# A fused convolution and spectral mixer: the order of ScalarE's copies around the border distances, the place of the third kept product, and the number of TensorE's first dummy products

## The chip, the cores and the metric

The kernel runs on the eight cores of one Trainium2 chip, one image to a core, with no traffic between the cores. The metric is the device time of the slowest core in microseconds. A core has five engines: TensorE (PE in the profile, its weight loads are PEld), VectorE (DVE), ScalarE (ACT), GpSimd (POOL) and SyncE (SP). They run their own instruction lists in order and meet through semaphores. TensorE's clock has two levels, 1.2 and 2.4 GHz.

## The reference, cut to what matters

The first layer turns an image of 64 by 64 pixels and 16 channels into gates; the second is a spectral mixer on the gated image. What this change touches is the first layer's oriented pooling:

```
theta = pi * sigmoid(conv(relu(conv(x, w3, b3)), w1, b1))
for t in range(-4, 5):                       # along (cos, sin) and along (-sin, cos)
    acc += bilinear_sample(x, yy + t * vy, xx + t * vx)     # coordinates clipped at the border
r = relu(conv(concat(tan_feat, nor_feat), wr, br))
w = sigmoid(conv(r, we, be));  x = (alpha_tan + alpha_norm) * x
```

The second layer is a layer norm, a 2D Fourier transform, a pointwise matrix with gelu, the inverse transform, and a residual, then again a layer norm, a 3 by 3 depthwise convolution with gelu, and a residual.

## The kernel before, in words

A core's work is one straight program; the lists of the five engines are written out by hand and nothing is scheduled. Its stages, in time:

1. Start. While the image windows `win` and the weights `front_w` arrive, TensorE multiplies a tile of zeros by itself (`keep_clock`, dummies: nothing reads what they write). Then come the 3 by 3 convolution (three row offsets, four groups of 32 output rows, into `conv_ps`), the angle, and the projection of the image to eight channels per direction, with more dummies between.
2. The turned sums. `TILES` names 19 offsets (a, b). For each, TensorE makes one sum in one PSUM bank: `from_tangent(s)` writes the half from the tangent direction (partitions 0 to 63 as rows), and `from_normal(s - 1)` adds the other half to the sum before it (partitions 64 to 127). The table `TURNED_BANKS` gives each sum its bank, so a bank is used again three, four or five sums later, and TensorE waits until its former sum has been read. ScalarE copies the first twelve (`KEPT`) to SBUF with `keep(s)`; of the last seven, the far ones, VectorE reads the bank itself.
3. The products. VectorE multiplies each of the 19 sums by its weight, in the order of `PRODUCTS`, a kept sum or a far one, whichever the table says. TensorE adds the products up in bank 0 (`folded`), with small setup products in between.
4. The border. Pixels whose sample is clipped get a correction. GpSimd turns the direction along the image's left and right border into distances `side_t`; ScalarE makes nine absolute distances (`side_far`) and one relu over all (`side_h`); GpSimd then makes weights and sums from them (`side_w` to `ends`, lines 488 to 505) and raises `side_done`; TensorE waits for that before it adds `ends` and `side_r` to the same bank as the products.
5. The gates, the norms, the transforms and the depthwise convolution, all unchanged.

The semaphores that matter: `turned_ps` (sum finished), `kept_sb` (copied), `prod_made`, `side_t_made`, `side_far`, `side_h_made`, `side_done`, `win_loaded`. In stage 2 of the kernel before, ScalarE's list goes: kept sums 0 to 4, three border distances, sum 5, three distances, sum 6, three distances, sum 7, the relu, sums 8 to 11.

Of the kernel before, what the change touches and what calls it, by code (L numbers as in the profile page):

```python
# [18 lines left out]
T = LENGTH // 2  # L19
# [29 lines left out]
TURNED_BANKS = [7, 4, 5, 6, 0, 7, 5, 6, 0, 7, 5, 6, 7, 5, 6, 1, 2, 7, 5]  # L49
KEPT = 12  # L50

PRODUCTS = [0, 1, 12, 2, 3, 13, 4, 14, 5, 15, 6, 16, 7, 17, 8, 18, 9, 10, 11]
PROJ_FIRST = 2


PIECES = [(6, 0, 8, 0), (7, 0, 4, 1), (4, 4, 4, 1)]
KEEP_Z = 5
KEEP_START, KEEP_PROJ, KEEP_TURN, KEEP_NEAR, KEEP_PART, KEEP_NORM = 8, 3, 3, 1, (2, 1), ((8, 6, 8), (4, 2, 6))

CHANNEL_OF = [CH * h + 2 * q + c for q in range(4) for h in range(2) for c in range(2)]  # L60

# [188 lines left out]
def oriented_mixer(nc, win_in, img_in, zeros_in, edges_in, front_in, place_in, turn_in, late_in, masks_in, spec_in, out,  # L250
                   front_at, place_at, turn_at, late_at, masks_at, spec_at):
    with ExitStack() as ctx:
# [5 lines left out]
        def S(name):  # L258
            if name not in sems:
                sems[name] = ctx.enter_context(nc.semaphore(name))  # L260
            return sems[name]
# [268 lines left out]
        def _(act):  # L530
# [23 lines left out]
            def minus(j):  # L554
                return place_sb[:, place_at["minus"][1] + j + T:place_at["minus"][1] + j + T + 1]
# [4 lines left out]
            def far(n):  # L560

                act.activation(far_ps[n], tab[:, :, n - 1:, :], ACT.Abs, bias=minus(n)).then_inc(S("far_made"), 1)

            def keep(s):

                act.wait_ge(S("turned_ps"), s + 1)
                copy(kept[:, s, :], turned_ps[s][:, :]).then_inc(S("kept_sb"), 1)
# [3 lines left out]
            def side_far(j0, j1):  # L571

                for j in range(j0, j1):
                    ins = act.activation(side_h[:, T + j, :], along, ACT.Abs, bias=minus(j))  # L574
                ins.then_inc(S("side_far"), 1)
# [4 lines left out]
            act.wait_ge(S("hats_made"), 1)  # L580
            far(3)
            far(4)
            for s in range(1, 5):
                keep(s)
            act.wait_ge(S("side_t_made"), 1)
            side_far(-4, -1)
            keep(5)
            side_far(-1, 2)
            keep(6)
            side_far(2, 5)  # L590
            keep(7)
            act.wait_ge(S("side_far"), 3)
            flat = side_h[:, :, :].rearrange("p j n -> p (j n)")
            act.activation(flat, flat, ACT.Relu, bias=1.0, scale=-1.0).then_inc(S("side_h_made"), 1)  # L594
            for s in range(8, KEPT):
                keep(s)

            act.wait_ge(S("late_loaded"), 32)
            act.wait_ge(S("setup_ps"), 1)
# [55 lines left out]
        def _(v):  # L655
# [110 lines left out]
            v.wait_ge(S("near_w_made"), 3)  # L766
            for s in PRODUCTS:
                a, b = TILES[s]
# [92 lines left out]
        def _(pe):  # L861
# [77 lines left out]
            def folded(n):  # L939

                nonlocal folds
                ins = None
                for _ in range(n):
                    s = 0 if folds == 0 else 1 + PRODUCTS[folds - 1]
                    rows = slice(64 * (folds % 2), 64 * (folds % 2) + 64)
                    pe.wait_ge(S("prod_made"), folds + 1)
                    ins = mm(acc[rows, :], fold, prod[:, s, :], folds < 2, False)
                    folds += 1
                return ins
# [4 lines left out]
            for s, (a, b) in enumerate(TILES):  # L954
# [7 lines left out]
                elif before:  # L962
                    pe.wait_ge(S("prod_made"), 2 + PRODUCTS.index(before[-1]))
                elif turned_ps[s] is bank[5]:
# [13 lines left out]
            folded(10)  # L978
            pe.wait_ge(S("prod_made"), 2 + PRODUCTS.index(16))
            pe.wait_ge(S("late_loaded"), 32)  # L980
# [176 lines left out]
```

## Time and profile before

| what | value |
|---|---|
| time, median of three runs | 101.98 us (101.89 to 102.16) |
| time of the profiled execution | 101.77 us |
| span of its slowest core (core 1), first to last instruction | 100.0 us |
| spans of all eight cores | 93.1 to 100.0 us |
| busy on core 1 | PE 91.6, PEld 60.4, DVE 45.2, ACT 35.8, POOL 32.2 us |
| chain that ended last on core 1 | PE 74%, ACT 9%, DVE 7%, DMA 4% |
| row PEclk of the page, 40 slices of core 1 | 9 in the first 39, 7 in the last |

The time is that of the slowest core and of what lies around its span: 101.77 - 100.0 = 1.77 us in this execution. The page is that of core 1. Rows of other cores come from the same execution. A timeline row gives a start, the time from there to the end of its last instruction, engine, line, operation and tiles, and in brackets how long the engine had been idle and what released it. In these rows one matmul of float32 operands counts as two records (x16 is eight dummies). A row's instructions overlap a little, so that the next row can begin before it ends.

### The profile page before, as it was taken

The page shows a single profiled execution, that of the slowest core. Times are in us where ns is not written, and L with a number is a line of the kernel's source. Part 1 is how long each engine was busy: PE and PEld are TensorE (multiplying, and loading weights), DVE is VectorE, ACT ScalarE, POOL GpSimd, SP SyncE. Part 2 cuts the span into 40 slices and gives each one's busy share as a digit, 9 for nine tenths or more (in the row PEclk, how much of TensorE's full clock was granted, in tenths as well). Part 3 has the DMA queues.
Part 4 walks back from the last instruction along what each step waited for, and adds up shares of the span by engine and source line. Part 5 has one row for each costly group of instructions (what it writes and reads, how often), then busy time and mean ns, then how long its engine had stood idle before and what let it go on. Part 6 is the DMA issues. An engine that isn't in the chain of part 4 may idle for free.

```text
span 100.0 us, 2141 instructions; the slowest of 8 cores (93.1 to 100.0 us)
## 1 busy us (share of the span) xinstructions
PE 91.6 (92%) x896; PEld 60.4 (60%) x896; DVE 45.2 (45%) x114; ACT 35.8 (36%) x77; POOL 32.2 (32%) x58
## 2 busy tenths in 40 slices
PE   5999999999999799999999978996999999899960
PEld 5847989634541354224366677896289989775420
DVE  0000842950998079993000176735209276650210
ACT  5002004407699600002102482635663262642130
POOL 7300002987995999984700022000000000000000
PEclk9999999999999999999999999999999999999997
DMA  1979820013000000000000000000000000000022
GB/s 29 256 179 252 238 92 0 5 24 64 0 7 3 0 0 0 0 7 0 7 0 0 0 0 0 0 7 0 0 7 0 0 7 0 0 7 0 0 52 52
DMA packets 2286, 3.23 MB, mean 32 GB/s; under 512 B 1040, under 2 KB 1424, under 8 KB 2276
## 3 DMA queue, kind: packets, MB, share of 16 engines
q1 hardware_dynamic: 2132, 3.00, 11.9%
q8 instruction: 7, 0.11, 0.5%
q10 hardware_dynamic: 144, 0.09, 0.3%
q14 instruction: 3, 0.02, 0.1%
HBM read 2.81 MB, written 0.28 MB: 31 GB/s over the span
## 4 chain that ended last, share of the span: by engine, by line
PE 74%; ACT 9%; DVE 7%; DMA 4%; issue 2%; SPq 0%; ACTq 0%
PE bank L862 74%; DMA win<-in_win 4%; ACT kept L531 3%; ACT side_h L574 2%; ACT side_h L594 1%; DVE st L812 1%; DVE x L793 1%; DVE st L796 1%; PE bank L1053 1%; DVE kept L822 1%; ACT prod L531 1%; ACT prod L615 1%; ACT st L626 1%; ACT hid L539 0%; DVE st L820 0%
## 5 line engine op out<-in xcount | busy, mean ns | idle before, releaser
L862 PE MATMUL bank<-clock_zeros 128*128 128x128 f32 x120 | 21.1, 331 | 1.0 <-DVE clock_zeros L664 1.0
L862 PEld LDWEIGHTS bank<-clock_zeros 128*128 128x128 f32 x120 | 18.1, 232 | 2.6 <-issue 1.2
L862 PE MATMUL bank<-near_sum,turn_c 64*64 64x512 f32 x60 | 19.2, 619 | 0.2 <-ACT kept L531 0.2
L862 PE MATMUL bank<-near_diff,turn_c 64*64 64x512 f32 x60 | 19.2, 621 | 0.0
L862 PEld LDWEIGHTS bank<-near_sum,turn_c 64*64 64x64 f32 x60 | 6.5, 139 | 9.1 <-issue 7.6
L862 PE MATMUL bank<-near_sum,place_c 64*64 64x512 f32 x16 | 10.4, 769 | 0.7 <-ACT kept L531 0.7
L862 PE MATMUL bank<-projp,turn_c 64*64 64x512 f32 x16 | 10.4, 771 | 0.0
L862 PE MATMUL bank<-prod,place_c 128*64 128x512 f32 x40 | 9.5, 602 | 0.0
L531 ACT ACTIVATE kept<-bank 128x512 f32<-128x512 f32 x12 | 6.9, 593 | 5.2 <-PE bank L862 5.1
L443 POOL TENSOR_TENSOR near_sum<-projp 128x512 f32<-128x512 f32 x3 | 3.8, 1272 | 13.6 <-ACT projp L531 13.6
L779 DVE TENSOR_TENSOR prod<-kept,bank 128x512 f32<-128x512 f32 x12 | 7.8, 677 | 0.0
L862 PE MATMUL bank<-spec_c,prod 128*64 128x64 f32 (+1 forms) x224 | 7.1, 221 | 0.2 <-DVE prod L371 0.2
L531 ACT ACTIVATE prod<-bank 128x256 f32<-128x256 f32 (+1 forms) x10 | 4.3, 429 | 7.8 <-PE bank L862 6.9
L862 PEld LDWEIGHTS bank<-spec_c,prod 128*64 128x64 f32 (+1 forms) x224 | 6.6, 129 | 0.4 <-ACT prod L531 0.3
L862 PEld LDWEIGHTS bank<-near_diff,turn_c 64*64 64x64 f32 x60 | 6.4, 139 | 0.0
L862 PE MATMUL bank<-zT,cw 112*128 112x256 f32 (+1 forms) x18 | 5.7, 459 | 0.1
L862 PEld LDWEIGHTS bank<-prod,place_c 128*64 128x64 f32 x40 | 2.5, 136 | 5.2 <-issue 4.5
L862 PEld LDWEIGHTS bank<-zT,cw 112*128 112x128 f32 x18 | 3.2, 189 | 2.6 <-issue 2.4
L382 DVE COPY prod<-bank 64x256 f32<-64x256 f32 x6 | 2.5, 421 | 4.3 <-PE bank L862 4.2
L784 DVE TENSOR_SCALAR rT<-bank,late_w 128x128 f32<-128x128 f32 x1 | 0.3, 350 | 9.1 <-PE bank L862 9.1
L600 ACT ACTIVATE hb<-bank,late_w 32x128 f32<-32x128 f32 x1 | 0.4, 358 | 11.4 <-PE bank L862 11.4
L862 PEld LDWEIGHTS bank<-front_w,win 96*64 96x64 f32 x64 | 3.7, 223 | 1.3 <-issue 1.3
(168 smaller groups left out, 145.6 us busy)
## 6 DMA issues: line engine op xcount, KB each, us to landing
late_w<-in_late SPq DMA_DIRECT2D x1, 968.0 KB, 6.8
spec_c<-in_spec SPq DMA_DIRECT2D x1, 416.0 KB, 9.1
win<-in_win SPq DMA_DIRECT2D x2, 198.0 KB, 3.6
turn_c<-in_turn SPq DMA_DIRECT2D x1, 256.0 KB, 4.9
img<-in_img SPq DMA_DIRECT2D x1, 256.0 KB, 8.5
out<-prod SPq DMA_DIRECT2D x2, 128.0 KB, 2.3
border<-border_scratch SPq DMA_DIRECT2D x2, 72.0 KB, 2.6
front_w<-in_front ACTq DMA_DIRECT2D x1, 89.0 KB, 3.6
```

Of the source, the lines that this page charges most:

```text
L382: return copy(dst, Z_ps[q][64 * kxh:64 * kxh + 64, :].rearrange("p (n r c i) -> p n r c i", n=8, r=2, i=2)[:, :, ri])
L443: pl.tensor_tensor(near_sum[:, n - 1, :], shifted(n), shifted(-n), ALU.add).then_inc(S("far_added"), 1)
L531: copy = lambda dst, src, **kw: act.activation(dst, src, ACT.Copy, **kw)
L574: ins = act.activation(side_h[:, T + j, :], along, ACT.Abs, bias=minus(j))
L594: act.activation(flat, flat, ACT.Relu, bias=1.0, scale=-1.0).then_inc(S("side_h_made"), 1)
L615: act.activation(tg[:, 32 * h:32 * h + 32, :, :].rearrange("p x s c -> p (x s c)"), gate_ps[h][:, :], ACT.Tanh, scale=0.5).then_inc(S("tg_ ...
L626: act.activation(st[:, 4, :], st[:, 3, :], ACT.Abs_reciprocal_sqrt).then_inc(S(f"ln{i}_root"), 1)
L779: v.tensor_tensor(pixels(prod[:, 1 + s, :]), pixels(turned), by_channel(weight), ALU.mult).then_inc(S("prod_made"), 1)
L793: v.scalar_tensor_tensor(out=x2[:, half, :], in0=sq[:, half, :], scalar=0.5, in1=img[:, half, :], op0=ALU.mult, op1=ALU.mult).then_inc(S(" ...
L796: ins = v.tensor_reduce(st[:, 0, half], x2[:, half, :], AX_X, ALU.add)
L812: v.tensor_reduce(st[:, 2, half], sq[:, half, :], AX_X, ALU.add).then_inc(S(f"ln{i}_square_sum"), 1)
L862: mm = lambda o, l, rhs, start=True, stop=True: pe.matmul(o, l, rhs, start=start, stop=stop, skip_group_check=True)
```

## The change

ScalarE's list: `keep(1)` to `keep(11)` now stand in one loop, and behind them the wait for `side_t`, all nine border distances in one call (so that `side_far` is raised once, not three times), and the relu. `PRODUCTS`: the kept product 2 now stands ahead of the far product 12; nothing else in the table moves. `KEEP_START`: ten first dummies, not eight.

```
-PRODUCTS = [0, 1, 12, 2, 3, 13, 4, 14, 5, 15, 6, 16, 7, 17, 8, 18, 9, 10, 11]
+PRODUCTS = [0, 1, 2, 12, 3, 13, 4, 14, 5, 15, 6, 16, 7, 17, 8, 18, 9, 10, 11]
-KEEP_START, ... = 8, ...
+KEEP_START, ... = 10, ...
@@ ScalarE
-            for s in range(1, 5):
+            for s in range(1, KEPT):
                 keep(s)
             act.wait_ge(S("side_t_made"), 1)
-            side_far(-4, -1)
-            keep(5)
-            side_far(-1, 2)
-            keep(6)
-            side_far(2, 5)
-            keep(7)
-            act.wait_ge(S("side_far"), 3)
+            side_far(-T, T + 1)
+            act.wait_ge(S("side_far"), 1)
             flat = side_h[:, :, :].rearrange("p j n -> p (j n)")
             act.activation(flat, flat, ACT.Relu, bias=1.0, scale=-1.0).then_inc(S("side_h_made"), 1)
-            for s in range(8, KEPT):
-                keep(s)
```

ScalarE, from the second kept sum to the first instruction behind this place, before (`kept` is a copy of a sum, `side_h` on line 574 a distance, on 594 the relu):

```order
L531 ACTIVATE kept<-bank 128x512 x4
L574 ACTIVATE side_h<-side_t,place_c 128x96 x3
L531 ACTIVATE kept<-bank 128x512
L574 ACTIVATE side_h<-side_t,place_c 128x96 x3
L531 ACTIVATE kept<-bank 128x512
L574 ACTIVATE side_h<-side_t,place_c 128x96 x3
L531 ACTIVATE kept<-bank 128x512
L594 ACTIVATE side_h<-side_h 128x864
L531 ACTIVATE kept<-bank 128x512 x4
L600 ACTIVATE hb<-bank,late_w 32x128
```

And ScalarE at the same place now, with the two copies of line 562 ahead of it:

```order
L562 ACTIVATE bank<-tab,place_c 128x128
L531 ACTIVATE kept<-bank 128x512 x11
L574 ACTIVATE side_h<-side_t,place_c 128x96 x9
L589 ACTIVATE side_h<-side_h 128x864
L593 ACTIVATE hb<-bank,late_w 32x128
L594 ACTIVATE mix<-bank,late_w 128x64
```

Nine distances and the relu, which stood between kept sums 4 and 8, now stand behind kept sum 11.

VectorE, the first products, before (a `prod` from `kept` is a near one, from `bank` a far one):

```order
L765 TENSOR_TENSOR bank<-bank,few 128x64
L779 TENSOR_TENSOR prod<-kept,bank 128x512 x2
L779 TENSOR_TENSOR prod<-bank,axis_w 128x512
L779 TENSOR_TENSOR prod<-kept,bank 128x512 x2
L779 TENSOR_TENSOR prod<-bank,weights 128x512
```

And VectorE there now:

```order
L758 TENSOR_TENSOR bank<-bank,few 128x64
L772 TENSOR_TENSOR prod<-kept,bank 128x512 x3
L772 TENSOR_TENSOR prod<-bank,axis_w 128x512
L772 TENSOR_TENSOR prod<-kept,bank 128x512
L772 TENSOR_TENSOR prod<-bank,weights 128x512
```

One near product went from behind the first far one to ahead of it. On TensorE only the count of the first row of dummies is another, ten for eight; GpSimd's and SyncE's lists are the same.

## Rows read from the trace of the kernel before

**Rows 1.** Cores: span, and mean granted TensorE clock (1 is full speed).
```profile
core 0: 93.2 us, clock 1.000
core 1: 100.0 us, clock 0.995
core 2: 93.9 us, clock 0.992
```

**Rows 2.** Timeline of TensorE on core 1: start, duration, operation, idle before.
```profile
1.04 3.78 PE L862 MATMUL bank<-clock_zeros 128*128 128x128 f32 x16 [1.04 <-DVE clock_zeros L664]
5.18 2.79 PE L862 MATMUL bank<-win,front_w 96*32 96x256 f32 x24 [0.35 <-DMA win<-in_win]
...
22.67 1.06 PE L862 MATMUL bank<-near_diff,turn_c 64*64 64x512 f32 x1
...
23.92 0.59 PE L862 MATMUL bank<-near_diff,turn_c 64*64 64x512 f32 x1
...
26.50 0.59 PE L862 MATMUL bank<-near_sum,place_c 64*64 64x512 f32 x1
...
35.26 0.61 PE L862 MATMUL bank<-near_sum,turn_c 64*64 64x512 f32 x1
```

**Rows 3.** Timeline of TensorE on core 0, the convolution.
```profile
4.82 1.88 PE L862 MATMUL bank<-win,front_w 96*32 96x256 f32 x24
```

**Rows 4.** Timeline of TensorE on core 2, the convolution.
```profile
4.80 2.59 PE L862 MATMUL bank<-win,front_w 96*32 96x256 f32 x24
```

**Rows 5.** Timeline of TensorE on core 3, dummies and convolution.
```profile
1.04 3.40 PE L862 MATMUL bank<-clock_zeros 128*128 128x128 f32 x16 [1.04 <-DVE clock_zeros L664]
5.16 1.51 PE L862 MATMUL bank<-win,front_w 96*32 96x256 f32 x24 [0.72 <-DMA win<-in_win]
```

**Rows 6.** Timeline of TensorE on core 6, the convolution.
```profile
5.55 1.51 PE L862 MATMUL bank<-win,front_w 96*32 96x256 f32 x24 [0.73 <-DMA win<-in_win]
```

**Rows 7.** Waits on core 0, 12 to 50 us: total, times, longest.
```profile
PE bank L862 <- ACT kept L531: 1.4, 4, 0.7
```

**Rows 8.** Timeline of TensorE on core 0, turned sums, folds and border.
```profile
18.82 0.59 PE L862 MATMUL bank<-near_sum,place_c 64*64 64x512 f32 x1
...
19.96 0.59 PE L862 MATMUL bank<-projp,turn_c 64*64 64x512 f32 x1
...
26.52 0.61 PE L862 MATMUL bank<-near_sum,place_c 64*64 64x512 f32 x1 [0.69 <-ACT kept L531]
...
26.54 0.64 PE L862 MATMUL bank<-near_sum,turn_c 64*64 64x512 f32 x1
...
28.43 0.61 PE L862 MATMUL bank<-near_sum,turn_c 64*64 64x512 f32 x1
...
34.01 4.51 PE L862 MATMUL bank<-prod,place_c 128*64 128x512 f32 x20
...
44.49 1.09 PE L862 MATMUL bank<-place_c,ends 128*64 128x64 f32 x16
```

**Rows 9.** Timeline of ScalarE on core 0, copies, distances and relu.
```profile
18.46 0.60 ACT L531 ACTIVATE kept<-bank 128x512 f32<-128x512 f32 x1 [0.26 <-PE bank L862]
19.32 0.60 ACT L531 ACTIVATE kept<-bank 128x512 f32<-128x512 f32 x1 [0.26 <-PE bank L862]
20.66 0.91 ACT L574 ACTIVATE side_h<-side_t,place_c 128x96 f32<-128x96 f32 x3 [0.74 <-POOL side_t L466]
...
24.50 0.92 ACT L594 ACTIVATE side_h<-side_h 128x864 f32<-128x864 f32 x1
...
27.70 0.60 ACT L531 ACTIVATE kept<-bank 128x512 f32<-128x512 f32 x1 [0.83 <-PE bank L862]
```

**Rows 10.** Timeline of VectorE on core 0, first far product and last three.
```profile
28.78 0.69 DVE L779 TENSOR_TENSOR prod<-bank,axis_w 128x512 f32<-128x512 f32 x1 [4.00 <-PE bank L862]
...
37.16 1.87 DVE L779 TENSOR_TENSOR prod<-kept,bank 128x512 f32<-128x512 f32 x3
```

**Rows 11.** Timeline of GpSimd on core 0, first and last of the border.
```profile
27.11 2.02 POOL L488 TENSOR_TENSOR side_w<-side_h,side_e 128x864 f32<-128x864 f32 x1
...
38.56 0.62 POOL L505 TENSOR_TENSOR ends<-side_r 64x40 f32<-64x40 f32 x2
```

More of the change, by code:

```diff
@@ L57 @@
 KEEP_Z = 5
-KEEP_START, KEEP_PROJ, KEEP_TURN, KEEP_NEAR, KEEP_PART, KEEP_NORM = 8, 3, 3, 1, (2, 1), ((8, 6, 8), (4, 2, 6))
+KEEP_START, KEEP_PROJ, KEEP_TURN, KEEP_NEAR, KEEP_PART, KEEP_NORM = 10, 3, 3, 1, (2, 1), ((8, 6, 8), (4, 2, 6))
 CHANNEL_OF = [CH * h + 2 * q + c for q in range(4) for h in range(2) for c in range(2)]
```

## The prediction

> **What bounds the kernel now.** I read the cores first, since the time is that of the slowest one. Seven of the eight cores end by 93.9 us and core 1 at 100.0 [rows 1]: what is above 93.9 belongs to one core alone. The reader should look for what that core does otherwise, and then for what all cores share.
>
> The timeline of TensorE on core 1 gives the first answer [rows 2]. Its eight dummies run from 1.04 to 4.82, the windows have not landed, TensorE is idle for 0.35 us, and the convolution then takes 2.79 us. On core 6 the same convolution takes 1.51 us [rows 6]. Matmuls of 512 columns on core 1 show 1.06 us at 22.67 and 0.59 us from 23.92 on [rows 2]. So from 5.18 to about 23.5 us core 1 ran at the lower of the two levels, 1.2 GHz, by its durations; the mean granted clock of 0.995 [rows 1] does not show it, so I go by durations. Before the level rose there, TensorE had been busy with such wide matmuls, where in the stretch ahead it had narrow ones and short dummies.
>
> The other cores show when the rise comes otherwise. On core 2 there is no gap and the convolution takes 2.59 us [rows 4]. A share x of it at the low level gives 2.79x + 1.51(1 - x) = 2.59, x = 0.84, so the level rose at 4.80 + 0.84 x 2.79 = 7.1 us. On core 0, also without a gap, 1.88 us gives x = 0.29 and 5.6 us [rows 3]. On core 3 it rose among the dummies: they take 3.40 us, not 3.78 [rows 2, 5]. Cores 3 and 6 had gaps of 0.72 and 0.73 us and yet a full-speed convolution [rows 5, 6]. Thus the moment varies from core to core, TensorE's idle time ahead of the convolution sometimes costs the rise, and of the cores without a gap shown here none missed it.
>
> The second answer is common to all cores. The waits on core 0 put 1.4 us of TensorE's idle time on ScalarE's copies, in four places [rows 7]. In the timeline, two copies that nothing disturbs begin 0.86 us apart [rows 9], the pace of the sums. Then three border distances take 0.91 us ahead of one copy, three times, and the relu 0.92 [rows 9]; TensorE gets its banks late. VectorE stands still for 4.00 us ahead of the first far product, which stands behind all this [rows 10].
>
> **The change part by part: the copies.** Call T(s) the tangent half of sum s, N(s) the normal half. On core 0, T(6) begins at 18.82 and the smooth pace would put T(12) at 18.82 + 6 x 0.857 = 23.96 (0.857 is the pace of rows 9, 0.86, to one more digit: two passes of the array at two sums for each 0.43 us). In fact T(12) begins at 26.52 and T(14) at 28.43 [rows 8]. With the distances gone from between, ScalarE copies each sum as it comes, 0.60 us against a pace of 0.86. That does not remove every wait. Sums 12, 13 and 14 take the banks of 9, 10 and 11, only three sums back. From the start of N(11) at 26.54 to T(14) at 28.43 lie 1.89 us, which are the sum, its copy and the handover [rows 8]; in the smooth stretch N(6) begins 19.96 - 18.82 = 1.14 us after T(6). So T(12) can't begin before T(9) + 1.14 + 1.89 = T(9) + 3.03, where three paces are 2.57: 0.46 us late, at 24.42. From there N(11) begins with T(12), as in the row at 26.54, and T(14) at 24.44 + 1.89 = 26.33. The gain at T(14) is 28.43 - 26.33 = 2.1 us. Bounds: 1.4 us if only the idle time of rows 7 goes; 2.75 us if the three-back banks cost nothing (23.96 + 2 x 0.857 = 25.68). Nothing here can start TensorE's sums later than before, as every copy of a sum begins earlier. I take 2.1.
>
> **What is late next: the border.** The distances now wait for the last copy. N(11) starts at 24.44; its copy began 1.16 us after it (26.54 to 27.70) [rows 8, 9], so at 25.60, and ends by 26.20. Nine distances at 0.30 each (a third of 0.91) make 2.73, the relu 0.92 [rows 9]: 29.85. GpSimd, which began its border work at 27.11, begins 2.74 later, and ends it not at 39.18 but at 41.92 [rows 11]. TensorE comes to the border at 44.49 before [rows 8] and at 42.39 now. The cover is 0.47 us; if it goes, TensorE waits for whatever is more, and this is the thinnest place of the change. GpSimd's later work, the weights of the mixing and of the last convolution, moves by the same 2.7 us; by the program TensorE uses it only behind the folds, the gates and the first norm. Behind the distances on ScalarE stand the setup copies, which TensorE feeds only after its first ten folds: no wait.
>
> **The third kept product.** VectorE comes to its wait at 28.78 - 4.00 = 24.78 us [rows 10]. The first far sum, finished 1.1 us after N(12) starts with T(13) at 25.28, is there at about 26.4, so one more product of 0.62 us (a third of 1.87) [rows 10] fits ahead of it. From 26.4 on sixteen products follow, to 36.3; before the last ended at 39.03. Is it worth time? The first ten folds begin at 34.01 - 2.1 = 31.9 [rows 8] and want ten products, of which the tenth is done near 30.1 with the new table and 30.7 with the old; later folds come after 36.3. So TensorE waits for VectorE under neither table: 0 us, covered by 1.2 to 1.8 us.
>
> **The ten dummies.** One dummy is 3.78 / 8 = 0.47 us at the low level [rows 2]. Ten end at 1.04 + 4.73 = 5.77 if the level does not rise before. The latest windows landed at 5.55 [rows 6], so on no core shown here would TensorE be idle ahead of the convolution, and core 1 becomes a core without a gap. Price on a core that had none: on core 2 the convolution begins at 5.77, runs low until 7.1 (0.49 of it) and then 0.51 x 1.51 = 0.77, to 7.9, against 7.4 before: 0.5 us later. Core 0 gives 0.5 as well. On core 6 it is 0 to 0.2. If core 1 rises no later than core 2, it ends with it.
>
> **The sum.** Slowest core: 93.9 (core 2) + 0.5 - 2.1 = 92.3 us of span, plus the 1.77 around it: 94.1 us. This stands on the execution of 101.77 us, 0.2 below the median of 101.98; that difference probably lies on a core at the low level, whose windows can land at another moment, and I don't add it.
>
> A page of the Trainium skill speaks against the largest term. "TensorE: Matmul & The Clock Gate", Part 1, says that for modeling the ramp costs under 1% of a typical kernel's span. By it the low stretch is worth at most 1.0 us of 100.0, and the result would be some 99.5 us. The rows disagree: core 1 ends 6.1 us, 6%, behind the next core.
>
> **The rivals.**
> First, a core stays low all the same: windows land later than ten dummies end, or the gap was not the cause. For it: cores 3 and 6 had larger gaps and rose, so a gap alone does not decide. Against: a core without one rose each time. Time: convolution at 5.77, not 5.18, +0.59. On such a core T(6) is at 26.50 and T(14) at 35.26 [rows 2]; without the distances 26.50 + 6 x 0.857 + 0.46 + 1.91 = 34.01, so -1.25. 101.77 + 0.59 - 1.25 = 101.1 us.
>
> Second, the border takes part of the gain: clocks as forecast, but GpSimd ends after 42.39. For it: its cover is 0.47 us. Against: I took the distances long, at the 0.30 us of a group of three that begins after a wait. With a border 1 to 2 us later than reckoned: 94.6 to 95.6 us, say 95.2.
>
> Third, the start of the kernel is worth under 1 us, as a mechanism here: core 1's lag comes from something other than the start, and the dummies give back at most 1.0. 101.77 - 1.0 - 1.25 = 99.5 us. Against it are the doubled durations ahead of 23.5.
>
> Fourth, slower: one core stays low, and its rise comes later than at about 23.5, because the wide sums that went before it begin 0.59 us later. Work at the low level takes 1.06 for 0.59 [rows 2], so each us of delay in the rise costs about 0.45 us. From 101.1 it passes 102.3 once the rise is some 2.7 us later. At 4 us later it is 102.9 us.
>
> **How the numbers follow.** Forecast 0.78, low core 0.10, border 0.07, small start 0.02, slower 0.03. Only differences over 0.3% count as faster or slower, about what this kernel's three runs (101.89 to 102.16) can tell from no change. The forecast's own range is 93.3 to 94.9: the copies' bounds give 94.1 + 0.7 = 94.8 and 94.1 - 0.65 = 93.4, and a rise at another moment moves it by some 0.1. To hold 8 in 10 it reaches into the border's case: 93.2 to 95.5. Faster takes forecast, border and small start, and most of the low core, which ends at 101.1 give or take 0.8: 0.94. Same 0.03, slower 0.03.
>
> **What would show it.** In the profile after: no core above about 92.6 us of span; ten dummies (x20) in 4.7 us or less and no idle time ahead of the convolution; convolutions between 1.5 and 2.2 us; ScalarE's copies 0.86 apart up to sum 11; T(12) and T(14) some 2.1 us earlier against the convolution's end; TensorE idle by waiting for `kept` at sums 12 to 14 alone, under 0.7 us in all; VectorE idle near 1 us ahead of the first far product; no wait of TensorE for GpSimd at the border. The prediction is wrong if a core still shows a convolution of 2.79 us, or if TensorE stands still at `ends`.

## The result, and the profile after

| | before | after |
|---|---|---|
| median | 102.07 us (101.89 to 103.27, four runs) | 93.80 us (93.70 to 93.86, four runs) |
| profiled execution | 101.77 us | 93.70 us |
| spans of its cores | 93.1 to 100.0 us | 91.1 to 91.9 us |

The ratio of the means is 0.917, 95% interval 0.910 to 0.924. By the spans of the cores, what moves the time of the kernel before from run to run is how many of them stay at TensorE's low level and for how long; in one execution of the 23 that ran beside the experiments below none did, and that one took 95.43 us. Another of the 23, of 112.14 us, in which all four cores of one die show granted clocks of 0.83 to 0.96, is a slow state and is left out of the counts below.

The page of the kernel after: the span, the busy times and the chain that ended last.

```profile
span 91.9 us, 2149 instructions; the slowest of 8 cores (91.1 to 91.9 us)
PE 84.3 (92%) x900; PEld 56.3 (61%) x900; DVE 45.2 (49%) x114; ACT 36.6 (40%) x77; POOL 32.3 (35%) x58
PE 81%; DVE 10%; ACT 4%; issue 2%; ACTq 0%
```

On the slowest core TensorE was busy for 91.6 us before; with two more dummies (four more records) it is now busy for 84.3. The chain has lost what it showed of the windows' DMA and of the distances on line 574. All cores now end within 0.8 us of each other, where core 1 stood 6.1 us behind the next [rows 1].

The timeline of TensorE at the start, cores 2, 0 and 5 in this order: dummies and convolution.

```profile
1.04 4.63 PE L855 MATMUL bank<-clock_zeros 128*128 128x128 f32 x20 [1.04 <-DVE clock_zeros L657]
5.60 2.00 PE L855 MATMUL bank<-win,front_w 96*32 96x256 f32 x24
...
5.61 1.51 PE L855 MATMUL bank<-win,front_w 96*32 96x256 f32 x24
...
1.04 4.12 PE L855 MATMUL bank<-clock_zeros 128*128 128x128 f32 x20 [1.04 <-DVE clock_zeros L657]
5.78 1.51 PE L855 MATMUL bank<-win,front_w 96*32 96x256 f32 x24 [0.62 <-DMA win<-in_win]
```

No convolution takes 2.79 us any more [rows 2]. On core 5 the level rose among the dummies, which therefore ended early, and the windows landed at 5.78: TensorE was idle for 0.62 us there, and kept the level. On core 2 it rose in the convolution, as before [rows 4], and core 2, which was the slowest but for core 1, is now the slowest.

TensorE's sums on core 0, and the folds and border, answering [rows 8]: sums 12 and 14, first fold, border.

```profile
24.76 0.61 PE L855 MATMUL bank<-near_sum,place_c 64*64 64x512 f32 x1
...
24.77 0.64 PE L855 MATMUL bank<-near_sum,turn_c 64*64 64x512 f32 x1
...
26.68 0.61 PE L855 MATMUL bank<-near_sum,turn_c 64*64 64x512 f32 x1
...
32.25 4.51 PE L855 MATMUL bank<-prod,place_c 128*64 128x512 f32 x20
...
42.73 1.09 PE L855 MATMUL bank<-place_c,ends 128*64 128x64 f32 x16
```

The convolution ended at 6.70 us before (4.82 + 1.88) [rows 3] and at 7.12 now (5.61 + 1.51), 0.42 later. Against it, sum 14 came after 21.73 us and comes after 19.56: 2.17 us gained, and the border matmuls keep that gain (37.79 to 35.61).

ScalarE, VectorE and GpSimd on core 0, answering [rows 9 to 11]: the last two copies, the distances and the relu; the three near products and the first far one; the border's first and last.

```profile
24.88 0.60 ACT L531 ACTIVATE kept<-bank 128x512 f32<-128x512 f32 x1 [0.26 <-PE bank L855]
25.93 0.60 ACT L531 ACTIVATE kept<-bank 128x512 f32<-128x512 f32 x1 [0.46 <-PE bank L855]
26.43 2.48 ACT L574 ACTIVATE side_h<-side_t,place_c 128x96 f32<-128x96 f32 x9
28.94 0.92 ACT L589 ACTIVATE side_h<-side_h 128x864 f32<-128x864 f32 x1
```

```profile
23.91 1.88 DVE L772 TENSOR_TENSOR prod<-kept,bank 128x512 f32<-128x512 f32 x3
27.02 0.69 DVE L772 TENSOR_TENSOR prod<-bank,axis_w 128x512 f32<-128x512 f32 x1 [1.23 <-PE bank L855]
```

```profile
30.01 2.02 POOL L488 TENSOR_TENSOR side_w<-side_h,side_e 128x864 f32<-128x864 f32 x1 [2.56 <-ACT side_h L589]
...
41.44 0.62 POOL L505 TENSOR_TENSOR ends<-side_r 64x40 f32<-64x40 f32 x2
```

ScalarE now waits for TensorE ahead of the copies of sums 3 to 10, 0.26 us each, and 0.46 us ahead of the last; before, TensorE waited for ScalarE, 1.4 us in all [rows 7], and now the waits of core 0 list no idle time of TensorE by a copy. VectorE stands still for 1.23 us, not 4.00. GpSimd waits 2.56 us for the relu and ends the border at 42.06, 0.67 us ahead of TensorE.

### The profile page after: what moved, and what is told of

Its sections match the earlier page's. It is cut to its first block, busy times and chain, and to the rows that moved or that the text cites. A ratio compares the mean times of both kernels' runs of the same rounds, so it can differ in the third digit from the quotient of the medians.

```text
span 91.9 us, 2149 instructions; the slowest of 8 cores (91.1 to 91.9 us)
## 1 busy us (share of the span) xinstructions
PE 84.3 (92%) x900; PEld 56.3 (61%) x900; DVE 45.2 (49%) x114; ACT 36.6 (40%) x77; POOL 32.3 (35%) x58
## 4 chain that ended last, share of the span: by engine, by line
PE 81%; DVE 10%; ACT 4%; issue 2%; ACTq 0%
PE bank L855 80%; DVE st L805 1%; DVE near_sum L684 1%; DVE x L786 1%; DVE st L789 1%; PE bank L1046 1%; DVE kept L815 1%; ACT projp L531 1%; ACT prod L531 1%; ACT prod L608 1%; DVE near_diff L692 1%; DVE tab L688 1%; ACT st L619 1%; ACT hid L539 1%; DVE st L811 1%
## 5 line engine op out<-in xcount | busy, mean ns | idle before, releaser
L855 PE MATMUL bank<-clock_zeros 128*128 128x128 f32 x124 | 19.5, 309 | 1.0 <-DVE clock_zeros L657 1.0
L855 PEld LDWEIGHTS bank<-clock_zeros 128*128 128x128 f32 x124 | 17.0, 214 | 2.5 <-issue 1.2
L855 PE MATMUL bank<-near_sum,turn_c 64*64 64x512 f32 x60 | 17.3, 593 | 0.2 <-DVE near_diff L692 0.2
L855 PE MATMUL bank<-near_diff,turn_c 64*64 64x512 f32 x60 | 17.4, 593 | 0.0
L855 PE MATMUL bank<-projp,turn_c 64*64 64x512 f32 x16 | 8.2, 602 | 0.0
L855 PE MATMUL bank<-near_sum,place_c 64*64 64x512 f32 x16 | 8.1, 598 | 0.0
L855 PEld LDWEIGHTS bank<-late_w,prod 128*128 128x128 f32 x32 | 3.6, 192 | 0.8 <-ACT prod L630 0.8
L772 DVE TENSOR_TENSOR prod<-bank,weights 128x512 f32<-128x512 f32 x6 | 4.1, 686 | 0.0
```

The lines of the kernel that those rows point to most:

```text
L772: v.tensor_tensor(pixels(prod[:, 1 + s, :]), pixels(turned), by_channel(weight), ALU.mult).then_inc(S("prod_made"), 1)
L855: mm = lambda o, l, rhs, start=True, stop=True: pe.matmul(o, l, rhs, start=start, stop=stop, skip_group_check=True)
```

## The experiments

Unless it is said otherwise, a kernel's time is the median of four executions, and a low core is one whose span is above 97 us.

**Ten dummies alone, and the copies alone.** The two halves of the change, each on the other's old ground.

```
e1: kernel before,  KEEP_START 8 -> 10
e2: kernel after,   KEEP_START 10 -> 8
```

> The kernel before with ten first dummies and nothing else. Theory of the forecast (the dummies close the gap ahead of the convolution, every core rises): 93.9 + 0.5 + 1.77 = 96.2 us, no convolution of 2.79 us, the copies' waits as before (1.4 us on a core). Rival (core 1's lag has another cause and the dummies give back at most 1 us): 101 us.

> The changed kernel with eight first dummies: the copies and the product table alone. Theory of the forecast: at least one core with a gap stays at the low level, convolution 2.79 us there; a low core gains 1.25 us from the copies: 101.98 - 1.25 = 100.7 us, and the cores that rise end near 93.2 - 2.1 = 91.1 us of span. Rival (the new order of the copies is what mends the low core): 93 to 94 us.

Ten dummies alone took 95.99 us (95.92 to 96.06), no core low in four executions, and TensorE's idle time by ScalarE's copies was 1.4 us on core 4, as before. The copies alone took 100.28, 102.29, 93.44 and 101.79 us, with one, three, no and three cores low. On core 5 of the first of these:

```profile
5.34 2.79 PE L855 MATMUL bank<-win,front_w 96*32 96x256 f32 x24 [0.52 <-DMA win<-in_win]
```

Idle ahead of the convolution, and then the low level through all of it; this core spanned 98.5 us and the other seven 90.9 to 91.5. So the order of the copies does not mend a low core, and the dummies do. The execution without one shows what the copies are worth on undisturbed cores: 95.43 - 93.44 = 2.0 us, and with ten dummies 95.99 - 93.80 = 2.2. The dummies' price where no core is low is 95.99 - 95.43 = 0.6 us with the old order of the copies and 93.80 - 93.44 = 0.4 with the new, each from a single execution with eight. The rival that the start is worth under 1 us has fallen: 102.0 to 95.4, where no core is low, is 6.6, and 102.0 to 95.99 with ten dummies alone is 6.0.

**The third kept product.**

```
e3: kernel after,  PRODUCTS = [0, 1, 12, 2, 3, 13, ...]
```

> The changed kernel with the old table of products (far product 12 ahead of kept product 2). Theory of the forecast: TensorE waits for VectorE under neither table, same time, 93.8 us within 0.2, VectorE's wait ahead of the far product longer by 0.6 us. Rival (the third kept product carries part of the gain): 94.4 us, later by one product of 0.6 us.

It took 93.92 us (93.84 to 94.02), against 93.80 and, on a later occasion, 93.87. On its core 7 VectorE waits 1.83 us ahead of the far product, 0.60 more than after, and TensorE does not notice: it comes to the border 35.63 us after the end of the convolution there, and after 35.61 on core 0 of the kernel after. What is left is 0.1 us, which these runs can't tell from nothing.

**Thirteen dummies.**

```
e4: kernel after,  KEEP_START 10 -> 13
```

> The changed kernel with thirteen first dummies. Theory of the forecast: all cores rise as with ten, and three more dummies cost what lies behind the landing of the windows, three times 0.24 us at the high level on a core without idle time: 93.8 + 0.5 to 0.7 = 94.3 to 94.5 us. Rival (more dummies make the rise earlier or surer, so that ten are still too few): 93.8 or less.

94.59 us (94.46 to 94.70), no core low: 0.8 us for three dummies, a little more than I gave. On core 1 the twenty-six records take 5.92 us and the convolution starts at 6.89; there the level rose so late that the added dummies were paid at the low level for the most part.

**Count or idle time.** In the kernel after, both the number of dummies and the idle time behind them have changed. Two kernels part them: ten dummies with a gap behind them, and eight that begin later and leave none.

```
e5:  pe.wait_ge(S("win_loaded"), 32)
    +pe.wait_ge(S("place_loaded"), 16)
e6:  KEEP_START 10 -> 8
    +v.memset(unread[:, :], 0.0)        # a tile of 128x1024 nothing reads
     v.memset(clock_zeros[:, :], 0.0).then_inc(S("zeros_made"), 1)
```

> The changed kernel, but the convolution also waits for the constants place_c, which land after the windows: TensorE stands idle between its ten dummies and the convolution. Theory (idle time ahead of the convolution costs a core the rise, unless it came among the dummies): in most executions at least one core stays low, 100 to 102 us, that core with a convolution of 2.79 us. Rival (it is the number of dummies that counts, ten are enough): all cores rise and only the later landing is paid, 94.3 to 94.8 us.

> The changed kernel with eight first dummies that begin about 1 us later, behind a clearing of an unread tile on VectorE, and so end near 5.8 us, as ten do. Theory (no idle time ahead of the convolution is what counts): all cores rise, the later start can put the rise later in the convolution: 93.8 to 94.6 us. Rival (the number counts, eight are too few): at least one core low, 100 to 102 us.

Ten with a gap took 101.65 us (101.43 to 101.71), with three, two, one and one cores low. Eight later took 94.34 us (94.30 to 94.54), no core low, though TensorE began only at 2.11 us and had two dummies fewer. The number is not the cause. The start on cores 1, 0 and 6 of the kernel with the gap, the three low ones of that execution, then the stretches of core 0 and the last of them on core 6 (columns: stretch, length, busy time of TensorE and records, granted clock, share of the DMA engines, GB/s):

```profile
6.28 2.79 PE L855 MATMUL bank<-win,front_w 96*32 96x256 f32 x24 [0.61 <-DMA place_c<-in_place]
...
6.86 2.02 PE L855 MATMUL bank<-win,front_w 96*32 96x256 f32 x24 [1.78 <-DMA place_c<-in_place]
...
6.50 1.51 PE L855 MATMUL bank<-win,front_w 96*32 96x256 f32 x24 [0.83 <-DMA place_c<-in_place]
...
0.00:7.00 7.00, 4.18 (x24) 1.00 0.69 144
7.00:12.00 5.00, 4.94 (x54) 0.57 0.95 255
12.00:17.00 5.00, 5.00 (x64) 0.50 0.19 67
...
12.00:17.00 5.00, 5.00 (x50) 0.50 0.15 57
```

Core 1 missed the rise, as core 1 of the kernel before did. Core 0 is another case: its level had risen among the dummies (they took 4.04 us), it was idle for 1.78 us, and then the granted clock was 0.50, 1.2 GHz, from 12 to 17 us: it lost a level that it had. So did core 6, which was idle for only 0.83 us, had the convolution at the high level and then fell to 0.50. Core 5 of the same execution was idle for 1.64 us and kept it, so idle time is a risk to the level, not a certain loss.

This second case is the more frequent one here: of the seven low cores of the four executions five have a mean granted clock of 0.914 to 0.930, as cores 0 and 6, and two have 0.999, as core 1. In the kernel before it is the rarer: five of its 38 low cores have 0.914 to 0.924, the others 0.992 or more. For the start of the kernel before it is thus core 1 that counts here, and with it all the profiled executions: in the fourteen of this study 25 of 112 cores show idle time of 0.16 us or more ahead of the convolution; three of these, and none of the other 87, have a convolution of 2.79 us (0.35, 0.52 and 0.61 us idle). What else decides whether a core with idle time misses the rise is not shown.

**The border's cover.**

```
e7: +for j in range(-T, T + 1):
    +    act.activation(unread[:, T + j, :], along, ACT.Abs, bias=minus(j))
     side_far(-T, T + 1)
```

> The changed kernel with nine more absolute distances on ScalarE, written to a tile that nothing reads, ahead of the nine that count: the border's start on GpSimd moves by about 2.4 us. Theory of the forecast (the border has a cover of some 0.5 us): TensorE waits 1.8 to 2.0 us at the border, 95.6 to 95.8 us. Rival (the border is far off the path): 93.8 us.

96.26 us (96.16 to 96.31): TensorE does wait at the border, but the time is 0.5 us above what I expected. The border and the second fold behind it, on core 0 and then on core 2, and core 2's stretches:

```profile
44.50 1.15 PE L858 MATMUL bank<-place_c,ends 128*64 128x64 f32 x16 [1.59 <-POOL ends L506]
45.82 1.08 PE L858 MATMUL bank<-prod,place_c 128*64 128x512 f32 x4
...
45.55 1.64 PE L858 MATMUL bank<-prod,place_c 128*64 128x512 f32 x4
...
40.00:45.00 5.00, 3.42 (x25) 1.00 0.00 0
45.00:50.00 5.00, 5.00 (x31) 0.66 0.01 2
```

The wait is 1.6 us idle, 1.8 us by the start of the border (42.73 to 44.50 on core 0), as expected. Behind it the granted clock falls to 0.66 over 45 to 50 us on core 2, where the same four records take 1.64 us, not 1.08. Cores 2, 4 and 5 show that and span 94.4 to 94.5 us; the five cores that kept their level span 93.0 to 93.9, core 0 93.2. A gap in the middle of the kernel was thus paid twice on some cores.

**Four banks back, the distances in between, and nine dummies.** The prediction put 0.65 us on the banks of sums 9 to 11, used again three sums later. Three kernels came of that.

```
e8, e10: TURNED_BANKS = [..., 7, 5, 6,  0, 7, 5, 1, 2, 7, 5]     # sums 12 to 14: were 7, 5, 6
e11: as e8, and for s in range(6, KEPT): side_far(s - 10, s - 9); keep(s)   # then side_far(2, T + 1)
e12: as e8, KEEP_START 10 -> 9
```

> The changed kernel with other banks for three far sums (12 in bank 0, 13 in 7, 14 in 5, the two last in 7 and 5 as before), so that a kept bank is used again four sums later, not three. Theory of the forecast (the three-back banks cost 0.65 us at sums 12 and 14): TensorE's sums end 0.65 us earlier, of which the border's cover of about 0.6 lets nearly all through: 93.2 to 93.4 us. Rival (the sums are bound by TensorE's own pace there, or the border takes it all): 93.8 us.

> The changed kernel once more, beside the three below on the same chip: 93.8 us, no core low in any execution.

> The kernel with kept banks four sums back, again: 93.5 us, 0.3 below the changed kernel on the same chip, if the first reading holds; if it was chance, the same as the changed kernel within 0.1.

> Four banks back, and the border distances one by one ahead of kept sums 6 to 11 and three behind them, in ScalarE's idle time between copies. Theory (with nine distances behind the last copy the border still has a cover of 0.6 us, so it binds nothing): GpSimd's border work begins some 1.6 us earlier, same time as four banks back, 93.5 us. Rival (the border holds back what four banks gave beyond 0.3 us): 93.1 to 93.2 us.

> Four banks back with nine first dummies: at the low level they end at 5.3 us, and windows land up to 5.8. Theory (idle time ahead of the convolution costs a core the rise): gaps up to 0.5 us on some cores, so that some executions have a low core at 100 us or more, and the others end near 93.2 us. Rival (nine are enough): 93.2 us in all executions.

Four banks back took 93.52 us (93.48 to 93.72) and, on another occasion beside the kernel after (93.87, 93.80 to 93.98), 93.67 (93.62 to 93.69): 0.2 to 0.3 us better, not 0.65. Where the rest stays, on core 7: the start of sum 14, VectorE's far product 14, and the start of sum 18, which now takes that product's bank.

```profile
26.58 0.59 PE L855 MATMUL bank<-near_sum,turn_c 64*64 64x512 f32 x1
...
29.48 0.68 DVE L772 TENSOR_TENSOR prod<-bank,weights 128x512 f32<-128x512 f32 x1
...
30.31 0.61 PE L855 MATMUL bank<-near_sum,turn_c 64*64 64x512 f32 x1
```

The convolution of this core ended at 7.59, so sum 14 came 18.99 us behind it, 0.57 earlier than in the kernel after (19.56): up to there the banks did cost about what the prediction gave them. The sums run without a wait up to sum 17; sum 18 begins 0.15 us after product 14 ends at 30.16, and the tangent half has lost its lead over the normal half, as at sum 12 of the kernel after. The first fold, at 32.45, comes 24.86 us behind the convolution, for 25.13 on core 0 of the kernel after: 0.27 of the 0.57 is left. The old wait has a successor on VectorE. With the distances in between, the time was 93.61 us (93.55 to 93.70), the same; GpSimd ends the border at 41.02 on core 4, 2.16 us ahead of TensorE. So the border held nothing back. With nine dummies four executions took 93.43 to 93.53 us, among the best single times of the study, and one took 101.99 with a core low. In the profiled one, which took 93.43, TensorE was idle ahead of the convolution on three cores, by 0.24 to 0.71 us, and all had risen; of the low one there is no trace, so that a gap lowered its core is likely and not shown.

Over all kernels of the study: with ten dummies and no added wait behind them, no core was low in 32 executions (96.3 us the longest, of e7); with eight from 1.04 us, at least one was in 21 of 22 executions of the kernel before and in three of four of the copies alone.

## Why the prediction was right, and where it was not

*The low core.* Right in cause and size. A rise was missed only behind idle time ahead of the convolution, with eight dummies and with ten, and never without it (e6, core 1 of e5, and the 25 cores with idle time against the 87 without); the count is not the cause. The slowest undisturbed core was the right measure of what is left. A page's rule stood against it: by the Trainium skill, "TensorE: Matmul & The Clock Gate", Part 1, the ramp costs under 1% of a typical span. Here a core that missed it lost 6.6 us of 102, over 6%, so the measurement decides against the rule.

*The dummies' price.* I said 0.5 us, measured 0.4 and 0.6. One step failed: that on no core TensorE would be idle ahead of the convolution. Cores 3, 4, 5 and 7 were, by 0.29 to 0.62 us, because a level that rises early makes the dummies end early, and because windows landed at 5.78, later than the 5.55 I had seen. It cost nothing, since just those cores had their level. That is in part luck: where the level does not rise, ten dummies end at 5.67, and windows that land at 5.78 come after that. In e10 the convolution of such a core began at 5.81, and the level rose in it all the same.

*The copies.* 2.1 us reckoned, 2.17 on core 0, 2.0 to 2.2 between kernels. T(12) was reckoned at 24.42 and T(14) at 26.33; with 0.42 for the later convolution that is 24.84 and 26.75, and the trace has 24.76 and 26.68. The upper bound, 2.75 with other banks, was wrong: without the three-back banks 0.57 of the 0.65 us shows at sum 14, but 0.2 to 0.3 in the time, as product 14 comes next. I had checked the far products against the folds but not against the banks that a faster TensorE would ask for.

*The border.* GpSimd's end was reckoned at 41.92 + 0.42 = 42.34, and came at 42.06, mostly as nine distances in a row take 2.48 us and not 2.73. Two smaller errors about cancel, which is luck: ScalarE began the distances at 26.43, where I had 26.20 + 0.42 = 26.62, and GpSimd began 0.15 us after the relu ended at 29.86, which I had not counted. The cover is 0.67 us, not 0.47. It is real (e7), and what I named as the price of losing it, the wait alone, was too little by what the lower level takes.

*The third product.* Worth nothing that these runs tell, as reckoned.

*The sum.* 94.1 forecast, 93.80 measured, 93.70 in the profiled execution; of these 0.4 us, 0.07 lie in the copies and 0.3 in the moment of the rise: core 2's convolution ended at 7.60 here, where I had 7.9. That moment was carried over from one execution and not worked out, so that it came so near is in part luck.

## What to carry to other kernels

When one core of several is slower by far, compare durations of one and the same matmul between cores before anything else; here some 18 us at the low level followed on 0.35 us of idle time. Size warm-up work by the latest arrival of what follows it, over all cores and several executions, and not by the median one. When a wait is removed, look up which resource the engine asks for next: here banks of TensorE's sums, held by ScalarE first, then by VectorE.

## What the runs showed of the hardware that I had not expected

A level that had risen can be lost behind a short idle time: 0.83 and 1.78 us on two cores of e5 and 1.58 to 1.62 on three of e7, while 1.64 on a third core of e5 and 1.59 on core 0 of e7 did no harm. The granted clock in the profile shows these falls (0.50 in e5, a mean of 0.66 over 45 to 50 us in e7), but reads 1.00 at the start of core 1 of the kernel before, where the durations are those of the low level; there only durations tell. And core 1 of the kernel before, which missed its first rise, stayed low until about 23.5 us [rows 2]: from 5.2 to 18.8 TensorE was busy for 13.52 of 13.60 us, with narrow matmuls and short groups of dummies, and the level rose among the wide sums behind them.
